# An adaLN block with routed experts on one core: the shared network cut into tiles between routed units, and padding written during attention

## What was changed

The shared network of batches 2 to 7 is no longer run by whole batches ahead of and behind the units, but as 24 tiles of 128 tokens, each inside the loop over the units: at steps 3 and 4, at 6 to 15, and at every second step from 16 to 38. A tile uses the one bank `misc`. The padding is written block by block: in each batch's attention the sync engine writes 512 padding rows for each expert, the block that this batch could reach, and the scatter of that batch waits for it; the eight padding writes at rows known only at run time are gone. GpSimd scatters of the last two batches are spread over the shared stage and units 5 to 8, the late tables are made one step earlier, and at the end GpSimd adds the two results of seven batches.

```diff
-FIRST_SHARED = 3
+FIRST_SHARED = 2
+TILE_STEPS = (3, 4) + tuple(range(6, EARLY_PAIRS)) + tuple(range(EARLY_PAIRS, UNITS))[0:24:2]
...
# sync engine
+            def pad_regions(b, experts):
+                for e in experts:
+                    first = e * REGION + T * b.n
+                    sp.dma_start(routed_dram[first:first + T, :].rearrange("(p t) r -> p (t r)", p=P),
+                                 pad_rows[:].rearrange("p t r -> p (t r)")).then_inc(padding_written, 16)
...
             def body(b, first, last):
                 spread_max(b, 1, use(b, "m1"))
+                pad_regions(b, (0, 1))
                 if not last:
                     load_stack(b.plus(1), 0)
                 load_x_again(b)
+                pad_regions(b, (2, 3))
                 spread_max(b, 2, use(b, "m2"))
...
+                pad_regions(b, (4, 5))
                 spread_max(b, 3, use(b, "m3"))
+                pad_regions(b, (6, 7))
+                if last:
+                    pad_ends()
...
             for u in range(UNITS):
-                if u == 13:
-                    pad_regions(range(0, E // 2))
-                if u == 14:
-                    pad_regions(range(E // 2, E))
                 if u == EARLY_PAIRS:
-                    sp.wait_ge(padding_written, 16 * (E + 1))
+                    sp.wait_ge(padding_written, 16 * (E * (B + 1) + 1))
                     sp.wait_ge(scattered, BATCH_ROWS * B)
+                    sp.wait_ge(tables_ready, 1)
...
# GpSimd
             for u in range(UNITS):
-                if u == 4:
-                    scatter(B_LAST)
+                if u == 1:
+                    rows_scattered(B_LAST.plus(-1))
+                if 5 <= u < 5 + TT:
+                    scatter(B_LAST, range(K_TOP * (u - 5), K_TOP * (u - 4)))
                 send_unit(u)
+            for b in range(B - 1):
+                pool.wait_ge(results_loaded[b], 16 * K_TOP)
+                pool.tensor_tensor(results[b][0], results[b][0], results[b][1], ALU.add).then_inc(sums_ready, 1)
...
# ScalarE
+            def tile_silu(q):
+                act.wait_ge(s_full, IC * FIRST_SHARED + q + 1)
+                act.activation(silu_t[q % 2], misc[:, 0:I], ACT.Silu).then_inc(s_silu, 1)
...
# VectorE
+            def tile_act(q):
+                dve.wait_ge(s_silu, IC * FIRST_SHARED + q + 1)
+                dve.tensor_tensor(act_t[q % 2], silu_t[q % 2], misc[:, I:2 * I], ALU.mult).then_inc(s_act, 1)
+            def tile_sum(q):
+                done = FIRST_SHARED + q
+                row = tile_of(q)
+                dve.wait_ge(s_down, done + 1)
+                dve.wait_ge(s_out, done)
+                dve.tensor_tensor(gated_t, misc[:, 0:C], gb_bc[:, row // TT, :], ALU.mult).then_inc(s_gated, 1)
+                dve.wait_ge(s_gated, done + 1)
+                dve.tensor_tensor(x1[:, row, :], x1[:, row, :], gated_t, ALU.add).then_inc(s_out, 1)
...
             for i in range(UNITS):
                 ahead = i + 2
+                if i - 1 in TILE_STEPS:
+                    tile_sum(tile_at(i - 1))
...
                 unit_act(i)
+                if i in TILE_STEPS:
+                    tile_act(tile_at(i))
...
# TensorE
-            shared_up(2, 0)
-            shared_up(2, 1)
+            def tile_up(q):
+                if q == 0:
+                    pe.wait_ge(misc_free, use(B_LAST, "lg_last") + 1)
+                else:
+                    pe.wait_ge(s_gated, FIRST_SHARED + q)
...
+                for m in range(2 * IC):
+                    last = pe.matmul(misc[:, m * P:(m + 1) * P], shared_w[:, m, :], h2T[:, tile_of(q) * P:(tile_of(q) + 1) * P],
+                                     start=True, stop=True)
+                last.then_inc(s_full, 1)
+            def tile_dn(q):
+                pe.wait_ge(s_act, IC * FIRST_SHARED + q + 1)
+                for j in range(IC):
+                    last = pe.matmul(misc[:, 0:C], act_t[q % 2][:, j * P:(j + 1) * P], shared_down[:, j, :],
+                                     start=(j == 0), stop=(j == IC - 1))
+                last.then_inc(s_down, 1)
...
             for i in range(UNITS + 2):
                 if i < UNITS:
                     unit_up(i)
+                if i in TILE_STEPS:
+                    tile_up(tile_at(i))
                 if i + 2 < UNITS:
                     unit_T(i + 2)
...
                 if i >= 2:
                     unit_dn(i - 2)
+                if i in TILE_STEPS:
+                    tile_dn(tile_at(i))
...
-            shared_up(FIRST_SHARED, 1)
-            for j in range(IC):
-                shared_up(FIRST_SHARED + 1, j)
-            shared_dn(FIRST_SHARED)
-            for b in range(FIRST_SHARED + 2, B):
-                for j in range(IC):
-                    shared_up(b, j)
-                shared_dn(b - 1)
-            shared_dn(B - 1)
```

More of the change, by code:

```diff
@@ L120, in adaln_block @@
         router_bias = sb("router_bias", [P, E])
+        silu_t = [qk_f[i][:, 0:I] for i in range(2)]
+        act_t = [qk_f[i][:, I:2 * I] for i in range(2)]
+        gated_t = hT[:, 0:C]
         shared_w = sb("shared_w", [P, 4, P])
@@ L152, in adaln_block @@
         x1 = sb("x1", [P, B * TT, C])
-        pad_row = sb("pad_row", [P, REC])
+        pad_rows = sb("pad_rows", [P, TT, REC])
         first_row = sb("first_row", [P, E])
@@ L171, in adaln_block @@
         turn_experts = sb("turn_experts", [P, TABLE // RING], I32)
-        end_row = sb("end_row", [P, E], I32)
         bias_direct = sb("bias_direct", [P, DIRECT, 2])
@@ L284, in adaln_block @@
         results_loaded = [sem(f"results_loaded{i}") for i in range(B)]
+        sums_ready = sem("sums_ready")
         out_ready = sem("out_ready")
@@ L381, in shared_bank, with tile_of, tile_at @@
         def shared_bank(b, j, which):
[L383 to L388, removed]
+            return mx_bank[j][:, which, :]
         def down_bank(b):
             return st_bank[(b + 1) % 2]
+        def tile_of(q):
+            return TT * FIRST_SHARED + q
+        def tile_at(step):
+            return TILE_STEPS.index(step) if step in TILE_STEPS else None
         def fill_of(f):
@@ L472, in adaln_block @@
         out_v = out.rearrange("b (p t) c -> p b t c", p=P)
-        OUT_ORDER = (3, 0, 4, 1, 5, 2, 6, 7)
         block = ctx.enter_context(nc.Block())
@@ L574, in _, with pad_ends @@
                 store_parts(B1, i)
+            def pad_regions(b, experts):
[3 more added lines that the diff above has]
+                                 pad_rows[:].rearrange("p t r -> p (t r)")).then_inc(padding_written, 16)
+            def pad_ends():
+                for e in range(E):
+                    sp.dma_start(routed_dram[e * REGION + TOKENS:(e + 1) * REGION, :], pad_rows[:, 0, :]).then_inc(padding_written, 16)
+                sp.dma_start(routed_dram[E * REGION:E * REGION + P, :], pad_rows[:, 0, :]).then_inc(padding_written, 16)
             def body(b, first, last):
                 spread_max(b, 1, use(b, "m1"))
+                if first:
+                    sp.wait_ge(pad_ready, 2)
+                pad_regions(b, (0, 1))
                 if not last:
@@ L611, in _ @@
                 sp.dma_start(weights[:, :, 2 * I + j * C:2 * I + (j + 1) * C], down_w[:, j * P:(j + 1) * P, :].rearrange("e i c -> i e c")).then_inc(routed_loaded, 16)
-            sp.wait_ge(pad_ready, 2)
-            sp.dma_start(routed_dram[E * REGION:E * REGION + P, :], pad_row[:]).then_inc(padding_written, 16)
             def load_unit(u):
@@ L623, in load_unit @@
                              ).then_inc(xu_loaded[slot], 16)
[L625 to L630, removed]
             sp.wait_ge(early_ready, 1)
@@ L635, in _ @@
             for u in range(UNITS):
-                if u == 13:
-                    pad_regions(range(0, E // 2))
-                if u == 14:
-                    pad_regions(range(E // 2, E))
                 if u == EARLY_PAIRS:
-                    sp.wait_ge(padding_written, 16 * (E + 1))
+                    sp.wait_ge(padding_written, 16 * (E * (B + 1) + 1))
                     sp.wait_ge(scattered, BATCH_ROWS * B)
+                    sp.wait_ge(tables_ready, 1)
+                if u == PAIRS:
                     sp.wait_ge(tables_ready, 2)
-                if u == PAIRS:
-                    sp.wait_ge(tables_ready, 3)
                 load_unit(u)
@@ L649, in _ @@
                 sp.wait_ge(yu_sent[slot], 16 * sends(slot, UNITS))
-            for b in OUT_ORDER:
+            for b in range(B):
                 for k in range(K_TOP):
                     sp.dma_start(results[b][k], result_v[:, k, b]).then_inc(results_loaded[b], 16)
-            for place, b in enumerate(OUT_ORDER):
-                sp.wait_ge(out_ready, place + 1)
+            for b in range(B):
+                sp.wait_ge(out_ready, b + 1)
                 sp.dma_start(out_v[:, b], x1[:, TT * b:TT * (b + 1), :]).then_inc(out_stored, 16)
@@ L693, in _ @@
```

(107 more changed lines are left out.)

## The program it belongs to

```python
x = x + ga * attention(layernorm(x) * (1 + ca) + sa)
h = layernorm(x) * (1 + cb) + sb                       # 8 x 512 x 128
shared = (silu(h @ shared_gate.T) * (h @ shared_up.T)) @ shared_down.T     # 128 -> 256 -> 128
scores, indices = top_k(sigmoid(h @ router_w.T + routing_bias), 2)         # 8 experts
scores = scores / sum(scores)
w = zeros(t, 8); w[t, indices] += scores
g = silu(einsum('th,ehi->tei', h, gate_w)); u = einsum('th,ehi->tei', h, up_w)
combined = einsum('tei,eih,te->th', g * u, down_w, w)
out = x + gb * (shared + combined)
```

## The kernel as it stood

| | |
|---|---|
| median of 3 runs | 652.66 us (647.47 to 655.75) |
| profiled execution, its own time | 654.73 us |
| span of the profiled execution | 653.0 us |
| busy: TensorE, VectorE, ScalarE, GpSimd | 612.0, 506.2, 406.1, 259.9 us |
| chain that ended last, by engine | TensorE 71%, VectorE 13%, ScalarE 5%, DMA 4% |
| DMA moved | 56.87 MB, 87 GB/s in the mean |
| TensorE busy, 0 to 450 us and 450 to 653 us | 426.12 and 185.89 us |

### Profiler output for the unedited kernel

How to read it: one execution, slowest core, us unless ns; L and a number is a source line. 1 busy time by engine, 2 the same in 40 slices (tenths; PEclk the granted TensorE clock), 3 DMA queues, 4 the chain that set the end, 5 groups by cost and what they waited for, 6 DMA issues and landing times.

```text
span 653.0 us, 10640 instructions
## 1 busy us (share of the span) xinstructions
PE 612.0 (94%) x3453; PEld 285.6 (44%) x3453; DVE 506.2 (78%) x1064; ACT 406.1 (62%) x790; POOL 259.9 (40%) x309
## 2 busy tenths in 40 slices
PE   4979999999999999999999999999999998998994
PEld 2413223333423333342333333323236897998763
DVE  4657887989888998988899888898847686444578
ACT  2224678686777768777777777767882653555520
POOL 4203022150444346145243623502524577777700
PEclk9757999999999999999999999999999998999998
DMA  3542322123232233222322222210172133322172
GB/s 105 130 81 68 86 64 86 54 70 93 78 86 78 70 86 115 70 79 85 103 69 82 78 66 71 76 59 18 35 219 76 34 111 103 99 76 80 54 276 112
DMA packets 49613, 56.87 MB, mean 87 GB/s; under 512 B 9834, under 2 KB 38796, under 8 KB 49557
## 3 DMA queue, kind: packets, MB, share of 16 engines
q1 hardware_dynamic: 43928, 46.26, 24.8%
q0 software_dynamic: 4320, 8.47, 3.8%
q10 hardware_dynamic: 1308, 1.46, 0.9%
HBM read 38.36 MB, written 17.92 MB: 86 GB/s over the span
## 4 chain that ended last, share of the span: by engine, by line
PE 71%; DVE 13%; ACT 5%; DMA 4%; issue 3%; POOL 2%; SPq 1%; ACTq 0%; DVEq 0%; POOLq 0%
PE pv L1584 16%; PE st L1573 15%; PE mx L1558 15%; PE mx L1764 8%; DVE neg_max L1054 5%; PE st L1778 4%; PE misc L1478 3%; PE misc L1451 3%; ACT pt L848 2%; PE mx L1719 2%; PE misc L1484 1%; DMA even_qk<-k_parts 1%; PE st L1729 1%; DMA results<-qs,home_u 1%; PE pv L1752 1%
## 5 line engine op out<-in xcount | busy, mean ns | idle before, releaser
L848 ACT ACTIVATE pt<-st 128x512 f32<-128x512 f32 x496 | 282.1, 598 | 106.6 <-PE st L1573 99.3
L1054 DVE TENSOR_REDUCE neg_max<-mx 128x2 f32<-128x1024 f32 x248 | 294.6, 1215 | 53.1 <-PE mx L1558 50.5
L1584 PE MATMUL pv<-pt,vs 128*32 128x512 f32 x1024 | 137.2, 608 | 0.3 <-ACT pt L848 0.3
L733 POOL DMA_INDIRECT routed<-rec,row_u x64 | 63.7, 996 | 131.8 <-PE pv L1584 115.4
L1573 PE MATMUL st<-even_qk 74*128 74x512 bf16 x256 | 89.5, 391 | 2.7 <-ACT pt L848 1.5
L794 POOL DMA_INDIRECT results<-qs,home_u x71 | 73.0, 1028 | 27.3 <-issue 20.6
L1573 PE MATMUL st<-qs,ks 74*128 74x512 bf16 x240 | 81.4, 383 | 1.8 <-ACT pt L848 1.1
L1558 PE MATMUL mx<-even_qk 72*128 72x512 bf16 x240 | 75.9, 399 | 7.0 <-DMA even_qk<-k_parts 3.9
L1558 PE MATMUL mx<-ks,qs 72*128 72x512 bf16 x256 | 76.5, 380 | 2.8 <-DVE neg_max L1054 2.5
L434 POOL TENSOR_TENSOR qk_r<-qk_f,qk_parts 128x512 f32<-128x512 f32 x15 | 17.4, 1161 | 110.4 <-DVE qk_parts L426 110.3
L1573 PEld LDWEIGHTS st<-even_qk 74*128 74x128 bf16 x256 | 20.8, 99 | 74.3 <-ACT pt L848 53.1
(11 more groups left out here) (212 smaller groups left out, 773.3 us busy)
## 6 DMA issues: line engine op xcount, KB each, us to landing
even_qk<-q_parts SPq DMA_DIRECT2D x48, 96.0 KB
qs<-q_parts SPq DMA_DIRECT2D x48, 96.0 KB
ks<-k_parts SPq DMA_DIRECT2D x48, 96.0 KB
even_qk<-k_parts SPq DMA_DIRECT2D x42, 96.0 KB
ks<-routed SPq DMA_DIRECT2D x28, 130.0 KB, 2.4
q_parts<-qk_parts SPq DMA_DIRECT2D x21, 128.0 KB
k_parts<-qk_parts SPq DMA_DIRECT2D x7, 384.0 KB, 2.4
x_in<-L_attn_x SPq DMA_DIRECT2D x8, 256.0 KB, 3.5
```

Of the source, the lines that this page charges most:

```text
L733: pool.indirect_dma_start(out=routed_dram, out_offset=bass.IndirectOffsetOnAxis(ap=row_u[:, k, t:t + 1], axis=0), in_=rec[b.par][:, k, t, ...
L848: act.activation(pt[n % 2][:, hh, :], score_bank(b, n, hh), ACT.Exp, scale=SCALE).then_inc(exp_done, 1)
L1054: dve.tensor_reduce(neg_max[g % 2][:, hh, 2 * half:2 * half + 2], mx_bank[half][:], AX_X, ALU.max, negate=True).then_inc(mx_free, 1)
L1584: last = pe.matmul(pv_bank[32 * hh:32 * (hh + 1), :], vs[b.par][:, j, HG * g + hh, :], pt[n % 2][:, hh, :], start=(n % Y_SLOTS == 0), stop ...
```

## Forecast, written ahead of the run

TensorE was taken to bound the kernel from the first unit: start 500.5, plus 100.8 + 31.3 us of products, 8 of waits (641), 4 to the reload (645), 22 for the last stretch: 667 us, range 657 to 681.

## On the chip

The kernel now needs 3.8% more time.

The median went from 653.51 us (10 runs, 647.47 to 656.64) to 679.25 us (10 runs, 674.87 to 682.02): a ratio of 1.0385, 95% interval 1.0346 to 1.0425. The profiled execution took 678.0 us, its span is 676.2.

What follows compares the result with a forecast made beforehand.

Steps and rivals of the forecast that it cites:

- TensorE bounds the units: From the first routed unit on, TensorE sets the pace: 2.84 us a pair of token blocks, 1.42 a single.
- the tiles therefore land on the path: Shared network of six batches between the units: 31.3 us of TensorE work where it is already full, delaying the last unit.
- the work was partly hidden before: In the kernel before, the shared network of five batches ran beside the reload of the results; no hidden share given.
- the padding costs nothing in the likeliest case: 17 MB more writes during attention: nothing counted in the likeliest case, a few us in the upper end.
- units start 5.2 us earlier: Batch 2's shared network no longer runs ahead of the units, so they start at 500.5 us instead of 505.7.
- most of the 12.6 us of waits in the units would go, and 8 stay: Between first and last unit's product: slack for the senders removes most waits; 8 us kept for the tiles' down products.
- 100.8 + 31.3: TensorE products in the units' stretch: 100.8 us for 28 pairs and 15 singles, plus 31.3 us of shared network.
- the last stretch takes 22 us: From reload to end: 6.3 MB of loads and stores at about 300 GB/s, with the last sum and store, 22 us.
- From the last product to the reload 4 us: Between the units' last product and the reload: 4 us as before, from 641 to 645 us.
- the sends: The step from the units' last product to the reload, put at 4 us as before.

## Afterwards

### Why the prediction was right on the side and short on the size

The prediction said 667 us, in a range of 657 to 681; 679.25 us was measured. The main cause of the loss is the place of the shared network of batches 3 to 7. Its 26 us of TensorE products (five batches at 5.22 us) ran behind the last unit, while the last blocks were sent, the results reloaded and VectorE added them up; the change put them between the units, in front of a reload that waits for the last unit. TensorE's busy time from the first to the last unit rose from 107.6 to 141.1 us, its idle time only from 6.0 to 6.4. Left out of the kernel before, this work freed 1.1% of the time, 7 us; left out of the kernel after, it freed 3.6 points, 23 us. Put back behind the units, with the rest of the change kept except GpSimd's sums and the order of the reload, the kernel took 657.7 us, 1.0101 times the time before (1.0038 to 1.0165), where the whole change takes 1.0385.

- **That TensorE bounds the units, and that the tiles therefore land on the path:** right for the kernel after, where a pair of blocks took 2.84 us without a tile and 4.26 with one, of which 1.33 are the tile's products. For the kernel before it is half of the picture. TensorE was idle there for 6.0 of 113.6 us, and GpSimd was the engine without a break: from the third unit on it issued 75 indirect DMAs in 99 us with 0.4 us of waiting beyond its usual gaps. The added products moved the limit from the two engines to TensorE alone, and GpSimd then waited 29.2 us. With the five batches left out of the changed kernel, which freed 23 us and not the full 26, GpSimd's waits in that stretch fall to 3.1 us: its sends are near the limit again.
- **That the work was partly hidden before:** right, and nearly three quarters of it: 7 of 26 us were on the path, through VectorE's products and sums in the last stretch.
- **That the padding costs nothing in the likeliest case:** right. With the new padding alone, in place of the writes at run time, the kernel took 651.01 us, a ratio of 1.0003 (0.9976 to 1.0031), although the DMA moved 17 MB more.
- **That units start 5.2 us earlier, since batch 2 no longer runs ahead:** right. They started 7.0 us earlier in the profile, 2.1 of them from an earlier end of attention. But the lead didn't last: TensorE then waited 2.0 us for the last batch's work on VectorE and GpSimd, and the third unit's product came at 505.55 against 509.97, 4.4 us earlier.
- **That most of the 12.6 us of waits in the units would go, and 8 stay:** this step failed, and it is the term most undersized. The stretch of the units took 147.5 us and not 140.5; with 100.8 + 31.3 = 132.1 us of unit and tile products in it, 15.4 are left. What is left is not all waits, and neither were the 12.6: TensorE was idle for 6.4 us of the 15.4, and for 6.0 us of the 12.6 before. The rest, in both, is work that the sum left out, as the last batch's router, and products that took longer than their usual time. GpSimd did get its slack, and waited 40.6 us for ScalarE's results where it had waited 6.7, but that took nothing off TensorE's idle time: new waits took the place of the old. Five of the six tiles in single blocks cost 0.7 us each, 3.5 in all: between a tile's up and down products TensorE has only a transpose and one small down product to do, 0.56 us, against 0.39 on ScalarE and 0.43 on VectorE and the way between. The second tile waited 2.1 us for the one bank that all tiles share, since VectorE empties it behind the router's work, and that work hung on an exponential that ScalarE had to load a table for (1.28 us); the products behind that wait took 1.7 us longer at a lower clock.
- **That the last stretch takes 22 us:** 25.2. Bytes were counted there, and not that GpSimd's new sums slow VectorE: its operations took 1.63 to 1.75 us beside them and 0.69 alone, and with the sums moved to VectorE the stretch took 23.1. The kernel's time didn't show it: 675.8 us, a ratio of 1.0375 (1.0335 to 1.0414) against 1.0385.
- **From the last product to the reload 4 us:** 4.8.

Together in the profile: 7.0 for the units, 3.2 for the last stretch, 0.8 for the sends, less 1.8 for the earlier start, are the 9.2 us between 667 and the span of 676.2; the median stands 3.1 above that span. The waits, the last stretch and the sends were all put too small, and only the earlier start worked the other way, so the forecast fell short.

What stays open is the last part of the loss. With the five batches put back behind the units 1.0% is left (0.4 to 1.65), and with the five batches left out of both kernels the changed one is still 8.7 us slower (652.98 us against 644.26). The traces show where this may lie, but no run tested it. With the five batches left out of the changed kernel, GpSimd stood 6.0 us waiting for the third unit's result, behind the second tile's wait, and waited 3.1 us more up to its last send. With them put back, it waited 2.9 us behind the third unit where the kernel before has 0.4, and the reload came 2.2 us later than there. Nor did any run take the tile's waits away cleanly: with the chain spread over two steps, TensorE's waits in the single blocks shrank by 0.3 us a tile, but six down products waited 7.1 us for VectorE, TensorE's idle time in the units grew from 6.4 to 9.5 us, and the time was 1.0445 times that of before.

### What to carry to other kernels

Work that fills an idle engine behind a barrier can be cheap there (7 us for 26 us of products here), and filling in "gaps" ahead of the barrier with it is only a gain if that engine really has gaps. Compare the engine's busy time between the first and the last step before the barrier with the length of that stretch: here it left 6.0 us. Length less the products of the steps alone left 12.6, for the stretch held other work too. Look as well for the other engine that has no break there. The engine's busy time over the whole kernel says nothing on this, for it was the same before and after (612.0 and 613.5 us); what told it was one stretch where TensorE and the DMA were busy at once, and were not any more.

When small work is woven into a pipeline, look at the shortest step it goes into and at what covers the trip through the other engines there, and at what stands ahead of it in their queues.

### What the runs showed of the hardware

VectorE and GpSimd slow each other when both add from SBUF. VectorE's 128x512 float32 operations took 0.69 us alone and 1.63 to 1.75 beside GpSimd's sums, and three of GpSimd's in a row took 4.78 us, 1.59 each, against 1.26 for its first. The Trainium skill says why in "SBUF — State Buffer", section "SBUF: two separate sides": the two engines share a pair of ports, and when VectorE has two inputs from SBUF and GpSimd reads SBUF, the one that starts first holds the pair for its whole instruction. The traces agree: with both at work VectorE's operations started 1.67 us apart in the mean (659.46 to 666.13 us), not far below the 0.69 + 1.26 us that one of each takes alone. That nothing else takes part, no run here shows.

A short wait of TensorE can cost more than itself. Windows of the kernel after around the second tile (length, then busy us and instructions of TensorE's products, its weight loads, VectorE, ScalarE and GpSimd, the granted clock, DMA share, GB/s):

```profile
515.00:520.00 5.00, 2.90 (x19) 2.50 (x18) 4.12 (x23) 2.98 (x6) 1.73 (x2) 0.89 0.19 53
520.00:525.00 5.00, 5.00 (x32) 4.60 (x31) 2.41 (x10) 1.65 (x5) 1.96 (x2) 0.77 0.15 44
```

and the chain there:

```profile
517.61 1.16 PE misc L1790 x8
518.99 1.66 PE st L1777 x8
520.64 0.85 PE misc L1798 x4
521.50 2.21 PE mx L1763 x8
```

TensorE stood 2.1 us, and the granted clock fell from 1.00 in the 5 us before to 0.89 and 0.77 in these two windows, a mean between its two levels of 1.2 and 2.4 GHz; from 525 us it was 1.00 again. The three products behind cost 1.66, 0.85 and 2.21 us where they take 0.89, 0.44 and 1.73 at the full clock: 1.7 us on top of the wait.

The padding's 17 MB of writes in attention raised the DMA's mean rate from 87 to 109 GB/s over the whole kernel. TensorE's busy time in the first 450 us stayed at 426.1 us, before and after.
